# Splitting the last three experts' weights 27 slots later on GpSimd

**Profiler page.** One profiled execution on the slowest core, in us unless ns is written; L12 is line 12 of the kernel. 1 busy time (PEld: TensorE's weight loads), 2 busy tenths in 40 slices (PEclk: granted clock), 3 DMA queues, 4 the chain that ended last, 5 costly groups with the idle time before them and its releaser, 6 DMA issues.

```text
span 222.5 us, 4092 instructions; the slowest of 8 cores (219.1 to 222.5 us)
## 1 busy us (share of the span) xinstructions
PE 196.9 (88%) x1340; PEld 151.6 (68%) x1340; DVE 159.2 (72%) x384; ACT 160.6 (72%) x366; POOL 123.2 (55%) x168
## 2 busy tenths in 40 slices
PE   7770989999999999999988799769689999999991
PEld 7650667777677678677855677448589888888861
DVE  2591489999778669886997673835848677777772
ACT  2460489988999689899458883845679988888840
POOL 2510055379998769899989999943402022222231
PEclk9998599999999999999999999999999999999999
DMA  4995009600282304620321120000000000000001
GB/s 106 286 199 101 1 2 264 116 0 0 89 206 87 97 19 94 176 94 3 94 44 50 8 89 1 4 0 1 0 3 0 1 3 0 0 0 0 3 0 49
DMA packets 13941, 12.75 MB, mean 57 GB/s; under 512 B 1504, under 2 KB 11872, under 8 KB 13920
## 3 DMA queue, kind: packets, MB, share of 16 engines
q1 hardware_dynamic: 13344, 12.29, 22.1%
q10 hardware_dynamic: 576, 0.20, 0.4%
HBM read 8.03 MB, written 0.26 MB: 37 GB/s over the span
## 4 chain that ended last, share of the span: by engine, by line
PE 48%; POOL 17%; DVE 15%; DMA 7%; issue 6%; ACT 4%; SPq 1%; DVEq 0%; POOLq 0%; ACTq 0%
PE bank_s L370 10%; PE bank_s L264 7%; POOL t_prob L697 7%; PE bank_t L402 7%; PE bank_o L352 6%; PE bank_t L274 5%; DMA t_KL<-t_KL 4%; PE bank_qkv L237 4%; DMA t_wq<-wqT_dram 4%; DVE t_nmax L531 3%; PE bank_o L402 3%; DVE t_KL L642 2%; PE bank_yu L307 2%; PE bank_qkv L251 2%; POOL t_score L715 1%
## 5 line engine op out<-in xcount | busy, mean ns | idle before, releaser
L697 POOL TENSOR_SCALAR t_prob<-t_prob,t_rden 128x512 f32<-128x512 f32 x64 | 46.6, 729 | 34.4 <-DVE t_rden L544 32.0
L531 DVE TENSOR_REDUCE t_nmax<-bank_s 128x1 f32<-128x512 f32 x64 | 43.8, 685 | 15.2 <-PE bank_s L264 14.1
L439 ACT ACTIVATE t_prob<-bank_s,t_nmax 128x512 f32<-128x512 f32 x64 | 44.2, 691 | 10.9 <-DVE t_nmax L531 10.5
L454 ACT ACTIVATE t_PT<-bank_t 128x512 f32<-128x512 f32 x64 | 38.1, 598 | 9.5 <-PE bank_t L274 9.4
L642 DVE TENSOR_TENSOR t_KL<-t_prob,t_KH 128x512 fp32r<-128x512 f32 (+1 forms) x52 | 31.5, 606 | 16.0 <-ACT t_KH L501 15.3
L274 PE MATMUL bank_t<-t_ident,t_prob 128*128 128x128 f32 x256 | 39.0, 275 | 2.9 <-ACT t_PT L454 2.8
L274 PEld LDWEIGHTS bank_t<-t_ident,t_prob 128*128 128x128 f32 x256 | 30.7, 140 | 14.5 <-issue 3.9
L264 PE MATMUL bank_s<-t_KH,t_Q 128*128 128x512 f32 x64 | 31.8, 497 | 8.0 <-DMA t_KL<-t_KL 6.4
L492 ACT ACTIVATE t_prob<-bank_s,t_b 128x512 f32<-128x512 f32 (+1 forms) x52 | 30.6, 588 | 10.0 <-PE bank_s L370 9.8
L926 POOL TENSOR_TENSOR t_PT<-t_PT 128x512 f32<-128x512 f32 x7 | 12.0, 1711 | 37.5 <-DVE t_PT L661 37.5
L352 PE MATMUL bank_o<-t_PT,t_V 128*64 128x256 f32 x256 | 31.2, 385 | 0.0
(11 more groups left out here) (205 smaller groups left out, 398.1 us busy)
## 6 DMA issues: line engine op xcount, KB each, us to landing
t_KH<-t_KH SPq DMA_DIRECT2D x8, 256.0 KB, 5.4
t_KL<-t_KL SPq DMA_DIRECT2D x8, 256.0 KB, 5.6
t_raw<-w1r_dram SPq DMA_DIRECT2D x8, 256.0 KB, 2.8
t_raw<-w2r_dram SPq DMA_DIRECT2D x8, 256.0 KB, 3.3
t_wk<-wkT_dram SPq DMA_DIRECT2D x2, 256.0 KB, 5.5
t_wq<-wqT_dram SPq DMA_DIRECT2D x1, 512.0 KB, 7.8
t_wv<-wvT_dram SPq DMA_DIRECT2D x1, 512.0 KB, 8.9
t_wo<-woT_dram SPq DMA_DIRECT2D x1, 512.0 KB, 10.0
```

Source lines behind the costliest of these rows:

```text
L439: act.activation(prob[:, r, :], bank_s[k % RING_S][:], ACT.Exp, bias=nmax[:, r:r + 1], accum_out=den[:, r:r + 1]).then_inc(exp_done, 1)
L454: act.activation(PT[:, g % GQ, :, i * P:(i + 1) * P], bank_t[kt % RING_T][:].rearrange("p (a q) -> p a q", a=IT), ACT.Copy).then_inc(t_out, 1)
L531: dve.tensor_reduce(nmax[:, r:r + 1], bank_s[k % RING_S][:], AX.X, ALU.max, negate=True).then_inc(max_done, 1)
L697: pool.tensor_scalar(prob[:, r, :], prob[:, r, :], rden[:, r:r + 1], 1.0, ALU.mult, ALU.mult).then_inc(p_scaled, 1)
```

**Timings so far.**

| | before |
|---|---|
| time, median of 3 runs | 224.05 us (223.88 to 224.5) |
| profiled execution: its own time | 224.21 us |
| profiled execution: span of the slowest core | 222.5 us (8 cores: 219.1 to 222.5) |
| granted TensorE clock, mean by core | 0.973 to 0.986 of full speed |
| TensorE matmul (PE) busy | 196.9 us, 88% |
| VectorE (DVE) busy | 159.2 us, 72% |
| ScalarE (ACT) busy | 160.6 us, 72% |
| GpSimd (POOL) busy | 123.2 us, 55% |
| scaling of a tile on GpSimd (L697, 128x512) | 64 times, mean 729 ns |
| chain that ended last | PE 48%, POOL 17%, DVE 15%, DMA 7%, issue 6%, ACT 4% |

**Computes.**

```python
h = _layernorm(x) * (1 + ca) + sa
x = x + ga * attention(h, wq, wk, wv, wo)      # 16 heads of 64, softmax
h = _layernorm(x) * (1 + cb) + sb              # u
xn = h * rsqrt(mean(h * h) + eps) * g          # g_shared or g_routed
y_e = gelu(xn @ W1_e + b1_e) @ W2_e + b2_e     # 2 shared and 8 routed experts, hidden size 512
h_r = sum over the top 2 of gk_e * y_e         # gk = sigmoid(h @ centroids) / sum, top 2
x = x + gb * (h + sum of shared y_e + h_r)
```

**Change tried.** The start of the second group of split steps goes from slot 49 to slot 76, so the 15 steps stand at slots 76 to 90 rather than 49 to 63. No operation is added or removed, and the order of the operations on the other engines is unchanged.

```diff
-MOD_AT, MOD_STEP, SPLIT_AT, LATE_SPLIT_AT, WARM = 3, 2, 14, 49, 20
+MOD_AT, MOD_STEP, SPLIT_AT, LATE_SPLIT_AT, WARM = 3, 2, 14, 76, 20
```

**Predicted.** GpSimd was taken to bound slots 49 to 64, with TensorE the limit once the steps moved. A gain of 3.0 us less a tail loss of 1.5 us gave 1.5 us less, 222.5 us, range 220.4 to 224.3 us.

**After the run.** The edit cost 1.1% of the run time.

| | before | after |
|---|---|---|
| time, median of 4 runs | 224.26 us (223.88 to 224.5) | 226.57 us (226.11 to 227.77) |
| ratio after to before | | 1.0113, 95% interval 1.0068 to 1.0157 |
| profiled execution: time, and span of the slowest core | 224.21, 222.5 us | 226.27, 224.5 us |
| granted TensorE clock, mean by core | 0.973 to 0.986 | 0.957 to 0.976 |
| PE, DVE, ACT, POOL busy | 196.9, 159.2, 160.6, 123.2 us | 200.2, 164.7, 160.7, 124.5 us |

What follows compares the result with a forecast made beforehand.

Steps and rivals of the forecast that it cites:

- GpSimd sets the pace of the last quarter of attention: Slots 49 to 64: with the 15 steps gone TensorE becomes the limit; gain at most 3.7 us, taken as 3.0.
- Small VectorE operations get slower beside the splits: Last quad's tail: small VectorE operations, 0.59 us beside splits against 0.30 without, were estimated to cost 0.5 us.
- The powers come late behind the steps: Last quad's tail: the second norm's power comes 0.7 us late, the routing scores' power 0.3 us more.
- The strongest way to end slower: TensorE's in-order stream limits slots 49 to 64, winning only 1 us; the tail loses 2.5 us: 225.5 us.
- The 14% for slower: Whole kernel: the chance given to ending slower by over 0.3%, 0.14.

**Why the prediction was wrong.**

The forecast was 222.5 us, 1.5 us less; it became 226.57 us, 2.3 us more. The main cause: the 15 split steps, put into the tail of the last quad, made it 6.3 us longer (16.1 to 22.4 us), above all because VectorE's operations on SBUF waited there for whole 128x512 operations of GpSimd. That outweighs the 4.2 us won in attention. With powers on a few elements in place of the steps, as long on GpSimd, the tail was 18.1 us: 4.2 of the 6.3 us went away though GpSimd was as long occupied.

- *GpSimd sets the pace of the last quarter of attention, and freeing it gains 3.0 us, at most the 3.7 us in which TensorE was idle.* The mechanism was right, the size too small. From slot 49 to slot 78 the kernel took 39.3 us before and 34.4 us after on the four cores whose clock stayed up, 4.9 us less. The bound failed because it counted two windows, 28 us of the 39.3: in the whole stretch TensorE was idle 5.4 us before and 1.4 us after, on the slowest core of each. So 4.0 of the 4.9 us were idle time, and the other 0.9 us were busy time, which fell from 33.9 to 33.0 us with as many matmuls (246 and 247). With the steps taken out of the tail too the kernel took 219.56 us against 223.6, 4.0 us less: that is the gain's worth at the end.
- *Small VectorE operations get slower beside the splits, by 0.5 us in this tail.* This is the step that failed. The figure came from one multiply that took 0.59 us beside splits and 0.30 without, as if an operation were made slower by a factor. It isn't a factor: an operation that contends waits until GpSimd's ends, up to 1.3 us, however short it is. The trace before already had such waits, in the routing of the first 128 tokens, which runs beside split steps: its 128x8 addition took 1.25 us (below) and its gate 1.24 us, where those of the last quad took 0.17 and 0.23. A comparison of 64 columns took 1.31 us for 0.22, a 128x8 addition 1.26 for 0.17, and a 128x256 subtraction 1.52 for 0.42. On the slowest core these waits made the way from the first power to the modulated norm 5.3 us for 2.8, and that from the routing power to the gate 7.2 us for 5.0: 4.7 of the 6.0 us by which its tail grew against the slowest core before. The rest, 1.3 us, came between these two, where TensorE ran at the lower clock and the routing power stood in the queue. With 15 steps that serve nothing added to the tail of the kernel before it was 22.4 us and the kernel 6.7 us slower.
- *The powers come late behind the steps, by 0.7 and 0.3 us.* Of the first nothing was seen: VectorE was held up for so long that GpSimd, with its three steps done, still waited 1.71 us for the sum of squares. The second was 0.4 us. With the steps replaced by powers, so that VectorE wasn't held up, the queue cost 2.0 us. A queue and the waits beside it hide one another here and can't be added.
- *TensorE's clock.* It was no term of the sum. In the tail TensorE waited 2.5 us for VectorE (it stood from 152.2 to 154.7 us on the slowest core), and after that its granted clock was 0.50, the lower of its two levels, 1.2 GHz, until about 161.5 us. A second drop came just ahead of the gates' transposes, which took 1.02 us in place of 0.60. I put at most about 1 us of the tail down to the first (from the second norm's transpose to its low part it was 3.9 us after, 3.0 before); on single cores a drop in the tail cost less: 0.65 us on the one core of the kernel before that had one of some 3.5 us, 0.15 us on the one core of the kernel with powers that had one of some 7 us. The second drop, on four of the eight cores, made the stretch behind 52.3 us on these and 51.2 on the others. Every core after had a drop in the tail and one core of eight before, so the drops go with the waits; no run held the clock up while the waits stayed, so its share rests on rows and not on a run.
- *The strongest way to end slower* was said to be 1 us won and 2.5 us lost, 225.5 us. The loss was named rightly as a place and was 6.3 us, and the gain wasn't small. The two errors in part cancelled: a gain that was 1 us too small and a loss that was almost 5 us too small. The 14% for slower were too few: where 15 operations are put onto the engine that shares its access with the one carrying the critical chain, the price of a single wait must be taken at its longest, and counted for each operation on the chain that meets one.

The wait that the trace before already had, GpSimd's operation and VectorE's beside it (start and length in us; TENSOR_SCALAR is the addition):

```profile
105.23 1.29 POOL L683 TENSOR_TENSOR t_ew2L<-t_raw,t_ew2H 128x512 fp32r<-128x512 f32 x1
105.29 1.25 DVE L621 TENSOR_SCALAR t_score<-t_score 128x8 f32<-128x8 f32 x1 [0.70 <-POOL t_score L715]
```

The lower clock after TensorE's waits, in windows of the slowest core after (window, its length, then busy time of TensorE, its weight loads, VectorE, ScalarE and GpSimd, the granted clock, and what the DMA moved):

```profile
152.00:154.00 2.00, 0.21 (x2) 0.01 (x1) 1.93 (x3) 0.00 (x0) 1.83 (x3) 1.00 0.00 0
154.00:156.00 2.00, 0.92 (x3) 0.63 (x3) 1.90 (x7) 0.41 (x3) 0.36 (x1) 0.70 0.31 86
156.00:158.00 2.00, 1.51 (x6) 1.35 (x6) 1.71 (x7) 1.81 (x6) 1.76 (x4) 0.50 0.56 176
...
162.00:164.00 2.00, 1.99 (x18) 1.78 (x17) 0.88 (x2) 1.46 (x5) 1.98 (x2) 1.00 0.00 0
```

In the first VectorE is busy 1.93 us with three operations, GpSimd 1.83 us with three, TensorE 0.21 us: it is the wait itself.

The Trainium skill ("SBUF — State Buffer", section "Who interferes with whom") has VectorE's second access to SBUF shared with GpSimd: a VectorE operation with two SBUF inputs contends with a GpSimd operation that reads SBUF, an operation such as `tensor_scalar` in its fast form too, and the later one "fully blocks" for the whole instruction. The rows agree for the 128x512 steps: the short operations of both kinds (the 128x64 comparison, the 128x8 addition) ended within 0.1 us of GpSimd's, and a `tensor_reduce`, of which that section says that it never contends on trn2, took 0.15 us beside one, as it does without.

**What to carry to other kernels.**

An engine that is idle in a stretch is not free room if the critical chain of that stretch runs through the engine with which it shares access: a short operation of VectorE there can be held for the length of one GpSimd operation. Put large GpSimd work where TensorE sets the pace with room on VectorE: with the same 15 steps behind the last gate the kernel took 219.56 us in place of 223.6, and the stretch that held them 51.3 us in place of 51.2, though most of the steps ran slower there. And take a moved block's gain and price each by a kernel that does only one of them; here the two added up within 0.4 us.

**What the runs showed of the hardware.**

- GpSimd's powers on 128x2 and 128x6 elements read and write SBUF and last 0.7 to 1.3 us, yet two-input operations of VectorE beside them kept 0.21 and 0.42 us. By the same section of the Trainium skill such an operation contends with any operation of GpSimd that reads SBUF; here the measurement decides: that an operation of GpSimd ran was not enough to hold VectorE. Whether it takes the many columns, or another kind of operation than a power, no run here separates.
- The wait goes both ways: with the steps behind the last gate, beside VectorE's 128x512 operations in the units, GpSimd's two-input steps took up to 1.85 us for 1.28, and its one-input steps up to 1.64 for 0.69.
- With each of GpSimd's 15 steps cut into two halves of 256 columns they took 19.2 us for 14.2 in all, contention included, and the tail 23.8 us for 22.4.
- In attention four of the eight cores after had a drop of the clock near slot 52 (granted 0.76 from 113 to 120 us on core 0) and took 35.7 to 36.0 us for the stretch that took the others 34.4. Before, core 0 had the same 0.76 in those 7 us, and its stretch was as long as on the other cores: while GpSimd set the pace, the clock cost nothing.
